# Three-stage audio layer: reordered work at both ends and between the stages, and one value group in every step

## What was changed

Token attention, start: the distances for the position bias and their exponential leave the start; the replication of the first keys is split between the queues of ACT and SP, and the second half of queries and keys is issued after the first keys have landed; the rows of ones are set for one of the two buffers, the other later. Token attention, body: `apply` is called for one key tile in every step. Between the stages: the transposition, projection and splitting of queries and keys of sequence 0 move into the last turn of the token attention; turn -1 of the second block loses them; its initial memsets move from POOL to DVE, and PE waits for them later; the Gelu table is loaded at the end of the first block. End: the last result is made by DVE in two parts, each stored when it is there, and five matmuls whose result is overwritten stand before the last transposition of the third norm.

Cut to its core:

```diff
--- before.py
+++ after.py
@@ -187,9 +187,13 @@
         for t, j in sorted(enumerate(Q_PART), key=lambda tj: tj[1]):
             sp.wait_ge((p_hi, p_mid, p_split)[j], 2)
             replicate_q(sp, 0, 0, t)
+        for t, j in sorted(enumerate(K_PART), key=lambda tj: tj[1]):
+            if j > 0:
+                sp.wait_ge((p_hi, p_mid, p_split)[j], 4)
+                replicate_k(sp, 0, 0, t)
+        sp.wait_ge(k_rep_done[0], REP)
         for t in range(TERMS):
             replicate_q(sp, 0, 1, t)
-        sp.wait_ge(p_split, 4)
         for t in range(TERMS):
             replicate_k(sp, 0, 1, t)

@@ -245,13 +249,8 @@
             pool.wait_ge(p_mid, i + 1)
             pool.tensor_tensor(parts["qk"[w]][:, 2, cols], qk_e[:, w, cols], parts["qk"[w]][:, 1, cols], ALU.subtract).then_inc(p_split, 1)

-        ahead["distances"](pool)
         for i in range(4):
             first_third(i)
-        pool.wait_ge(p_split, 4)
-        pool.memset(k_rep[KS:KM, :, :, :], 1.0).then_inc(ones_set, 1)
-        pool.wait_ge(ones_set, 1)
-        ahead["start_scales"](pool)

         def negative(n, which):
             t = {"q": qk_e[:, 0, :], "k": qk_e[:, 1, :], "v0": v_e[:, 0:4 * P], "v1": v_e[:, 4 * P:NT * P]}[which]
@@ -268,6 +267,16 @@
             pool.wait_ge(part_2, 2 * (n - 1) + i + 1)
             pool.tensor_tensor(parts[w][:, 2, 0:L], qk_e[:, i, :], parts[w][:, 1, 0:L], ALU.subtract).then_inc(qk_split, 1)

+        def ones_rows(i):
+            if i == 0:
+                pool.wait_ge(p_split, 4)
+            else:
+                pool.wait_ge(qk_split, 2)
+            pool.memset(k_rep[KS:KM, i, :, :], 1.0).then_inc(ones_set, 1)
+            pool.wait_ge(ones_set, i + 1)
+
+        ones_rows(0)
+        ahead["start_scales"](pool)
         negative(0, "v0")
         negative(0, "v1")
         for it in range(B):
@@ -277,14 +286,20 @@
                     negative(n, w)
                     residue(n, w)
                     third_part(n, w)
+                if it == 0:
+                    ones_rows(1)
                 negative(n, "v0")
                 negative(n, "v1")
+            if it == 0:
+                ahead["distances"](pool)
             if it == B - 1:
                 ahead["constants"](pool)
             if it > 0:
                 ahead["scales"](pool, it - 1, plain_wait)
         ahead["second_norm"](pool, 0, plain_wait)
         ahead["residual"](pool, 0)
+        for i in range(4):
+            ahead["middle_first"](pool, i)

     @block.scalar
     def _(act):
@@ -380,7 +395,6 @@
                 if s == 11:
                     middle_part(n, "k")

-        ahead["bias_exp"](act, 0)
         first_exp(0)
         first_high(0)
...
@@ -389,14 +403,16 @@
             first_high(i)
         first_middle(3)
         act.wait_ge(padded, PADDED)
-        for t, j in sorted(enumerate(K_PART), key=lambda tj: tj[1]):
-            act.wait_ge((p_hi, p_mid, p_split)[j], 4)
-            replicate_k(act, 0, 0, t)
+        act.wait_ge(p_hi, 4)
+        for t, j in enumerate(K_PART):
+            if j == 0:
+                replicate_k(act, 0, 0, t)
         exp_v(0, 0)
         exp_v(0, 1)
-        ahead["bias_exp"](act, 1)

         for it in range(B + 1):
+            if it == 1:
+                ahead["bias_exp"](act, 0)
             for s in range(STEPS):
                 c = probs_step(it, s)
                 for j in range(GH):
@@ -415,6 +431,8 @@
                     if j == 1:
                         between(it, s)
                 after(it, s)
+        ahead["bias_exp"](act, 1)
+        act.activation(warm[:, :], ident[:, 0:1], ACT.Gelu)

     @block.vector
     def _(dve):
@@ -521,12 +539,22 @@
                 maxima(it - 1, 3)
             if s in (6, 12, 18) and it < B:
                 maxima(it, s // 6 - 1)
-            if it == B and s == 2:
+            if it == B and s == 0:
                 ahead["repeat_weights"](dve)
                 ahead["normalise"](dve, 0)
             if it > 0 and s - 1 in turns(it):
                 k = turns(it).index(s - 1)
                 outputs(it - 1, k // 2, k % 2)
+            if it == B and s == 4:
+                ahead["turned_first"](dve, ps_misc, 0)
+            if it == B and s == 5:
+                ahead["turned_first"](dve, ps_misc, 1)
+            if it == B and s in (6, 7, 8, 9):
+                ahead["split_first"](dve, ps_misc, s - 6)
+            if it == B and s in (8, 10):
+                ahead["rest_first"](dve, (s - 8) // 2)
+            if 1 <= it <= 5 and s == 3:
+                ahead["bias_sigmoid"](dve, it - 1)

         def between(it, s):
             n = it + 1
...
@@ -588,8 +615,8 @@
                 pe.wait_ge(p_ready, cb * 96 + n - 2)
             else:
                 pe.wait_ge(z_copied, (4, 5, CONVS + 2)[n])
-            if cb == 0 and n == 0:
-                pe.wait_ge(ones_set, 1)
+            if cb < 2 and n == 0:
+                pe.wait_ge(ones_set, cb + 1)
                 pe.wait_ge(v_padded, 1)
             if kt == 0 and j == 0:
                 pe.wait_ge(mx_rows, 16 * (cb * QUARTERS + cs // NT + 1))
@@ -680,6 +707,10 @@
             if it > 0 and s in turns(it):
                 k = turns(it).index(s)
                 turn_outputs(it - 1, k // 2, k % 2)
+            if it == B and s in (3, 4):
+                ahead["turn_first"](pe, take, s - 3)
+            if it == B and s in (5, 6, 7, 8):
+                ahead["qk_first"](pe, take, s - 5)

         pe.wait_ge(warm_set, 1)
         for _ in range(9):
@@ -705,8 +736,7 @@
                     scores_T(it, *c, 1)
                 p = s - LAG - 2
                 cb, cs = (it, p) if p >= 0 else (it - 1, p + STEPS)
-                if 0 <= cb < B and cs % 2 == 1:
-                    apply(cb, cs - 1)
+                if 0 <= cb < B:
                     apply(cb, cs)
                 if s == 0 and it > 0:
                     turn_maxima(it - 1, 3)
...
@@ -849,14 +891,16 @@
         if k == 0:
             act.wait_ge(dist_made, N_DIST)
         else:
-            act.wait_ge(biased, 3)
+            act.wait_ge(biased, 6)
         act.activation(bias_fac[:, :], bias_fac[:, :], ACT.Exp).then_inc(biased, 1)

-    def bias_sigmoid(dve):
-        dve.wait_ge(biased, 1)
-        dve.tensor_scalar(bias_fac[:, :], bias_fac[:, :], 1.0, None, ALU.add).then_inc(biased, 1)
-        dve.wait_ge(biased, 2)
-        dve.reciprocal(bias_fac[:, :], bias_fac[:, :]).then_inc(biased, 1)
+    def bias_sigmoid(dve, k):
+        dve.wait_ge(biased, max(k, 1) + (k > 0))
+        if k == 0:
+            dve.tensor_scalar(bias_fac[:, :], bias_fac[:, :], 1.0, None, ALU.add).then_inc(biased, 1)
+        else:
+            cols = slice(L // 4 * (k - 1), L // 4 * k)
+            dve.reciprocal(bias_fac[:, cols], bias_fac[:, cols]).then_inc(biased, 1)

     def repeat_weights(dve):
...
@@ -913,6 +957,49 @@
             last = dve.tensor_scalar(nx1[:, t, :], hall[:, bass.ds(n * LP + t * P, P)], scale(n, 0, t),
                                      scale(n, 1, t), ALU.mult, ALU.add)
         last.then_inc(S["x_nx1"], 1)
+
+    def turn_first(pe, take, half):
+        if half == 0:
+            pe.wait_ge(made, N_MADE)
+            pe.wait_ge(S["x_nx2"], 1)
+        bank = take(first_copied, 1) if half == 0 else take(S["x_nx2T"], 1)
+        for t in range(4 * half, (4, NT)[half]):
+            last = pe.transpose(bank[:, (t - 4 * half) * P:(t - 4 * half + 1) * P], nx2[:, t, :], ident[:, :])
+        last.then_inc(S["x_turned"] if half else first_turned, 1)
+
+    def turned_first(dve, bank, half):
+        dve.wait_ge(S["x_turned"] if half else first_turned, 1)
+        lo, hi = 4 * half * P, (4, NT)[half] * P
+        dve.tensor_copy(nx2T[:, lo:hi], bank[:, 0:hi - lo]).then_inc(S["x_nx2T"] if half else first_copied, 1)
+
+    def qk_first(pe, take, i):
+        j, h = i // 2, i % 2
+        bank = take(first_left, i + 1)
+        if i == 0:
+            pe.wait_ge(by_term, 2)
+            pe.wait_ge(S["x_nx2T"], 1)
+        pe.matmul(bank[0:KS, 0:HALF], qk_w[:, j, :, :].rearrange("p a c -> p (a c)"), nx2T[:, h * HALF:(h + 1) * HALF],
+                  start=True, stop=True).then_inc(first_qk, 1)
+
+    def split_first(dve, bank, i):
+        j, cols = i // 2, slice(HALF * (i % 2), HALF * (i % 2) + HALF)
+        if i == 0:
+            dve.wait_ge(made, N_MADE)
+        dve.wait_ge(first_qk, i + 1)
+        dve.tensor_copy(part_a[:, j, cols], bank[0:KS, 0:HALF]).then_inc(first_high, 1)
+        dve.wait_ge(first_high, i + 1)
+        dve.scalar_tensor_tensor(left_a[:, j, cols], part_a[:, j, cols], take_out[:, j, 0:1], bank[0:KS, 0:HALF],
+                                 ALU.mult, ALU.add).then_inc(first_left, 1)
+
+    def middle_first(pool, i):
+        j, cols = i // 2, slice(HALF * (i % 2), HALF * (i % 2) + HALF)
+        pool.wait_ge(first_left, i + 1)
+        pool.tensor_copy(part_b[:, j, cols], left_a[:, j, cols]).then_inc(first_middle, 1)
+
+    def rest_first(dve, j):
```

(115 more changed lines are left out.)

3 lines of the change are left out of this document (removed).

## The computation

```python
# token attention, 8 heads of 16
q = _proj(x, WQ, BQ, N_HEAD)        # elu(conv1d_valid(x, W) + b), split into heads
k = _proj(x, WK, BK, N_HEAD)
v = _proj(x, WV, BV, N_HEAD)
attn = softmax(einsum('bhqd,bhkd->bhqk', q, k) / sqrt(dh))
h = einsum('bhqk,bhkd->bhqd', attn, v)

# gated attention unit, residual on the normalised input
nx = layer_norm(layernorm(h));  e = nx @ expand
q, k, linear, pre_gelu = split(e)              # 16, 16, 256, 256
gated = linear * gelu(pre_gelu);  local, v = halves(gated)
mask = where(causal, sigmoid(rel + position_bias_mult), -inf)
attn = softmax(q k^T / sqrt(16) + mask) v
h = h + layernorm(h) + concat(local, attn) @ project

# mixture of 64 experts with shared weights: top 2, capacity 128
h = h + ffn(layernorm(h))
```

## Where the time went without the edit

| | before |
|---|---|
| median of 3 runs | 871.01 us |
| the profiled execution | 871.81 us |
| its span on the core | 870.1 us |
| PE busy | 802.1 us (92%) |
| PE weight loads | 481.9 us (55%) |
| DVE busy | 666.9 us (77%) |
| ACT busy | 524.8 us (60%) |
| GpSimd (POOL) busy | 262.9 us (30%) |

### One profiled run, no edit

One profiled execution on the slowest core, in us unless ns is written; L12 is line 12 of the kernel. 1 busy time (PEld: TensorE's weight loads), 2 busy tenths in 40 slices (PEclk: granted clock), 3 DMA queues, 4 the chain that ended last, 5 costly groups with the idle time before them and its releaser, 6 DMA issues. The chain is left out here.

```text
span 870.1 us, 15486 instructions
## 1 busy us (share of the span) xinstructions
PE 802.1 (92%) x5641; PEld 481.9 (55%) x5641; DVE 666.9 (77%) x1586; ACT 524.8 (60%) x1132; POOL 262.9 (30%) x258
## 2 busy tenths in 40 slices
PE   8489999999999999999999999578999999999975
PEld 5144454454454454454454343247777778787764
DVE  5698889888888888889889887266878787876833
ACT  3157776776776776776777777453654635635512
POOL 4640140440340340340341203322233333241233
PEclk9699999999999999999999999879999999999988
DMA  4643032032041032041031001000000000000000
GB/s 107 68 57 72 1 76 55 1 81 48 1 84 45 1 83 47 1 89 40 1 75 37 1 1 50 0 1 1 1 19 2 19 19 1 20 9 11 20 17 19
DMA packets 32412, 27.93 MB, mean 32 GB/s; under 512 B 5232, under 2 KB 31056, under 8 KB 32336
## 3 DMA queue, kind: packets, MB, share of 16 engines
q1 hardware_dynamic: 31856, 26.35, 14.3%
q10 hardware_dynamic: 480, 0.59, 0.6%
HBM read 4.76 MB, written 3.06 MB: 9 GB/s over the span
## 5 line engine op out<-in xcount | busy, mean ns | idle before, releaser
L413 ACT ACTIVATE probs<-ps_a 128x384 f32<-128x384 f32 (+1 forms) x732 | 300.9, 485 | 89.9 <-PE ps_a L596 88.5
L503 DVE TENSOR_REDUCE neg_max<-ps_a 128x1 f32<-128x512 f32 (+1 forms) x384 | 257.2, 684 | 66.5 <-PE ps_a L612 62.1
L612 PE MATMUL ps_a<-k_rep,q_rep 96*128 96x512 bf16 (+3 forms) x768 | 190.7, 328 | 18.0 <-DMA k_rep<-parts_k 11.2
L596 PE MATMUL ps_a<-q_rep,k_rep 98*128 98x384 bf16 (+3 forms) x768 | 195.3, 323 | 7.1 <-ACT probs L413 2.4
L627 PE MATMUL ps_pv<-probs,v_hat 128*32 128x364 f32 (+3 forms) x1536 | 140.8, 484 | 0.2 <-ACT probs L410 0.2
L612 PEld LDWEIGHTS ps_a<-k_rep,q_rep 96*128 96x128 bf16 (+1 forms) x768 | 69.3, 103 | 115.5 <-DVE neg_max L503 35.9
L505 DVE TENSOR_REDUCE neg_max<-ps_a 128x2 f32<-128x472 f32 x192 | 122.9, 640 | 0.0
L596 PEld LDWEIGHTS ps_a<-q_rep,k_rep 98*128 98x128 bf16 (+1 forms) x768 | 77.1, 102 | 81.2 <-ACT probs L413 54.7
L627 PEld LDWEIGHTS ps_pv<-probs,v_hat 128*32 128x32 f32 (+1 forms) x1536 | 40.0, 109 | 61.1 <-issue 49.2
L889 POOL TENSOR_SCALAR rs_v<-mv 128x6 f32<-128x6 f32 x8 | 2.1, 266 | 177.2 <-DVE mv L875 177.2
L259 POOL TENSOR_SCALAR qk_e<-qk_e 128x748 f32<-128x748 f32 x14 | 38.0, 2715 | 44.3 <-ACT qk_e L318 44.3
(11 more groups left out here) (208 smaller groups left out, 1223.3 us busy)
## 6 DMA issues: line engine op xcount, KB each, us to landing
q_rep<-parts_q SPq DMA_DIRECT2D x96, 96.0 KB, 3.6
k_rep<-parts_k SPq DMA_DIRECT2D x90, 96.0 KB, 3.6
xT<-in_x SPq DMA_DIRECT2D x8, 375.0 KB, 4.0
out_h<-y_out SPq DMA_DIRECT2D x8, 320.0 KB
k_rep<-parts_k ACTq DMA_DIRECT2D x6, 96.0 KB, 7.1
q_rep<-max_T SPq DMA_DIRECT2D x32, 6.0 KB
w_sb<-in_w_T SPq DMA_DIRECT2D x2, 256.0 KB, 3.1
out_h<-y_out SPq DMA_DIRECT2D x8, 54.0 KB
```

What stands on the lines that cost most here:

```text
L413: act.activation(probs[0:rows(kt), n % RING, 0:w], ps_a[0:rows(kt), 3 + n % 3, 0:w], ACT.Exp, scale=DH ** -0.5).then_inc(p_ready, 1)
L503: dve.tensor_reduce(neg_max[0:rows(t), 0, col:col + 1], ps_a[0:rows(t), c, :], AX.X, ALU.max, negate=True).then_inc(sc_max, 1)
L596: pe.matmul(out[0:rows(kt), 0:QW[qh]], k_rep[0:KM, cb % 2, h, kt * P:kt * P + rows(kt)], q_rep[0:KM, cb % 2, qh, h, 0:QW[qh]], start=True, ...
L612: last = pe.matmul(out, q_rep[0:KS, it % 2, t // QT, h, t % QT * P:t % QT * P + rows(t)], k_rep[0:KS, it % 2, h, 512:L] if c == 2 else k_r ...
```

## Expected

PE, with DVE just behind, was taken to bound the attention body, and waits on chains the rest. Start 10, between stages 10, end 4 and body 5 sum to 29 us, giving 842 us, range 827 to 857 us.

## On the chip

Change in run time: -1.6%.

The kernel takes 858.77 us (median of 4 runs, 857.43 to 859.63) against 871.88 us before in the same series: a ratio of 0.9844, with a 95% interval of 0.9813 to 0.9876. It is faster by 13.1 us; 29 us were forecast, and the measured time lies 1.8 us above the range of 827 to 857 us. The profiled execution took 859.52 us, with a span of 857.6 us.

What follows compares the result with a forecast made beforehand.

Steps and rivals of the forecast that it cites:

- single groups would close the gap in which VectorE waits: Attention body: single groups of about 0.75 us close most of DVE's 0.57 us wait, net 0.05 us per pair, 5 us.
- The range's other side: Attention body: single groups costing PE 0.2 us more than half a pair add 38 us, about 880 us; slower 0.04.
- The start: Attention start: sending needed copies first and dropping the exponential save 9 us, a smaller clock fall about 1 us more.
- The stage change: Between the stages: moving sequence 0's setup, transposition and projection into the last turn cuts PE idle time, 10 us.
- The end: Kernel end: five extra matmuls keep the clock up, 3 us; DVE in two parts replaces POOL passes, 1 us.

Runs made afterwards that it cites:

- the kernel with the short reciprocals: The changed kernel with each of the four bias-factor reciprocals taking one column instead of 187, exponent cut at 0: 859.8 us, ratio 0.9862.

## Looking back

### Why the forecast was wrong

**The main cause.** The change consists of two parts with opposite signs. The new start, stage change and end, with the value sums (`apply`) of two key tiles back to back in every second step as before, take the kernel from 871.9 to 854.2 us, 17.7 us faster. One value group in every step, put alone into the kernel before, makes it 878.8 us, 6.9 us slower; on top of the new ends it costs 4.6 us (858.8 against 854.2 us). In the body of the token attention, from its first to its last row maximum, the single groups cost 9.2 us without and 9.0 us with the new ends. The forecast had booked them as a gain of 5 us.

**The step that failed: single groups would close the gap in which VectorE waits.** The forecast saw that a pair of 1.43 us lets VectorE wait 0.57 us, assumed that groups of about 0.75 us would hardly let it wait, and set a small cost of the extra entries against that, net 0.05 us of gain per pair. The gap did not close. With single groups alone, in the sequences two to eight, VectorE waited for scores 54.9 us in 116 waits instead of 56.1 us in 91: more waits, each shorter, the same sum. The extra entries were not small: a single group takes TensorE 0.82 us, so two take 2 x 0.82 - 1.43 = 0.21 us more than a pair. In the same sequences TensorE was busy 12.8 us longer, 5.6 us of its idle time were filled, and the stretch became 7.2 us longer (440.1 to 447.2 us). The last sequence, which has no convolutions, shows it step by step: a plain step with a pair takes about 2.76 us and one without 1.75 us, 4.5 us together; two steps with single groups take about 4.7 us. TensorE has 1.3 us of idle time in that whole sequence, before and after, so by the profile's busy times the whole lengthening, 52.8 to 55.6 us, is work of TensorE that takes longer.

**What is shown and what stays open.** That the single groups lengthen the body is shown twice, put in alone and taken out again. That both differences come to 9 us is partly chance: 2.2 of the 9.0 us with the new ends are the lower clock in the first sequence of that execution, and in the four sequences that carry the reciprocals of the position bias the single groups cost 0.3 us each instead of 0.8 us. ScalarE's waits do not explain the 9 us: it waits 29.3 us more ahead of its probabilities, and its idle time as a whole stays at 121 us. That TensorE's longer busy time is the cause is an accounting and no isolated test; the ends of matmuls are modelled, and its busy time is not its streaming time. The number of entries is not the whole of it either. Single groups at the end of the step, with as many entries as in the middle, made the plain steps of the last sequence 0.2 us shorter (2.12 to 2.23 us) and yet the kernel 924.0 us; there the group and the convolution of a step follow each other for 1.7 us, and ScalarE waits 1.30 us behind them. Two groups in the same step with scores between them took 882.1 us. Three groups in every third step, with the fewest entries, took 885.3 us, but there ScalarE also waited 64.1 us for free buffers for its probabilities. How long TensorE stays with work that makes no scores counts in these runs beside how often it turns to it; no run told the two apart.

**The range's other side.** The forecast named the right danger, that single groups cost TensorE more than half a pair, and gave it 38 us at 0.2 us per group. Measured it is 0.10 us per group of TensorE time (19.5 us of value matmuls over 192 groups) and 9 us on the path; in most sequences with convolutions single groups cost only 0.3 to 0.8 us each.

**The start: right in mechanism, partly given back.** 9 us were forecast for earlier scores and 1 us for the clock. The scores start 7.6 us earlier and the first row maximum comes 10.3 us earlier, although the first chain started 1.7 us earlier and not the 2.7 us that were forecast. But the clock did not fall less: it is 0.50 from 24 to 30 us, and the trace shows a second low stretch, 0.50 from 40 to 44 us and 0.53 from 44 to 48 us, where the kernel before ran at 0.77 and 1.00. With the new ends alone the first sequence is 2.3 us longer, all of it in its first nine steps. The clock accounts for most of that, by an estimate from two traces: it averaged 0.91 there and 0.95 before, and for the same work in the first sequence a mean clock of 0.88 instead of 0.92 cost 2.2 us. What the two passes of VectorE over the values add, which used to stand before the first row maximum, was not isolated. The reciprocal of the position bias, taken out of the start, came back inside the body: with pairs, the four sequences that carry a quarter of it take 65.63 us instead of 64.87 us, 3.0 us in all (with single groups it is only 0.2 us each). The forecast booked what left the start and not what it cost where it went.

**The stage change: right in mechanism, the size with some luck.** 10 us were forecast. Between the last attention output and the first expansion matmul of the second block 12.5 us became 0.5 us, and the last turn, with the moved projections in it, became 1.9 us longer: 10.1 us net. From the last row maximum to the second sum of sequence 0 the changed kernel gained 11.1 us (65.1 to 54.0 us); the five other kernels with the same new stage change take 55.9 to 58.6 us there. In the slowest of them, the one with pairs, 3.0 us of the difference are matmuls that ran at the low clock.

**The end: right, a little too low.** 4 us were forecast; from the second sum of sequence 0 to the end 5.5 us were gained. The clock stayed at 1.00 from 833 to 843 us, where the same work had run at 0.53; it does so in all six kernels that have the five extra matmuls and in neither of the two that lack them. From the second sum of the last sequence, 3.6 us of the gain lie before the last sum of the experts (3 us were forecast for the clock) and 2.1 us behind it, where VectorE makes the result in two parts (1 us was forecast).

**The sum.** In the profiled executions the start gained 10.3 us and gave back 2.3 and 3.0 us, the stage change gained 11.1 us, the end 5.5 us, and the single groups, with the clock of that execution, cost 9.0 us: 12.6 us, and the spans differ by 12.5 us (870.1 and 857.6 us).

**How a busy TensorE misleads.** TensorE's busy share rose from 92% to 95% with the change, and part of that rise is the 19.5 us that single groups add. The Trainium skill, "Perfetto Trace Analysis", section "Identifying the Most-Contended Engine", says that matmul busy time is no good measure of how close a kernel is to its limit. This trace agrees: TensorE was busy 15.3 us longer (802.1 to 817.4 us), and its value matmuls alone 19.5 us longer, for the same values.

### What to carry to other kernels

Cutting a burst of work into halves pays its fixed cost twice, and it need not shorten the waits of the engines that are held up: here they came more often, each shorter, with the same sum. A wait ahead of one group of instructions should be read beside the engine's idle time as a whole: ScalarE's wait ahead of its probabilities grew by 29 us while its idle time did not change. Where an engine feeds two others in turn, the place of the work that feeds neither should be tried too; beside a convolution the same group cost the kernel 65 us. Two changes that are made together should be costed apart, with a run of each alone. Work that is moved out of an exposed start has a price where it lands, and the moved lines should be priced there by the engine's slack in that step.

### What was not expected of the hardware

Which stretches ran at the low clock differed from kernel to kernel, and from execution to execution of one kernel. With pairs and the new ends the first expansion matmuls of the second block ran at the low clock (2.83 and 4.42 us), with single groups the same matmuls ran at the high one (1.49 and 2.75 us), which made up for 3.0 us of what the single groups had cost; why the clock fell differently was not tested. Four runs of the kernel with the short reciprocals spread from 856.7 us, at a mean granted clock of 0.990, to 862.0 us, at 0.978, so a difference of 2 us between two traces can be the clock alone. Value groups of three, with the fewest entries, did not lower the busy time of the value matmuls further: 160.3 us for single groups, 140.6 us for pairs, 139.5 us for triples.
